# A selective state-space layer with a mixture of experts on 8 cores: GpSimd makes near state 15's input, a scan of R goes ahead of a copy of u, and GpSimd waits sooner for VectorE's inputs

## The chip, the cores and the metric

The kernel runs on 8 cores of one Trainium2 chip, one program on all of them. The metric is the device time of one execution, in microseconds, which the slowest core sets. The cores exchange nothing: each works on its own piece of a sequence and reads and writes its own memory.

## The reference

The input is x, 2 sequences of 2048 tokens of 256 channels. Two residual blocks follow each other, each behind a layer normalisation.

```python
x = x + attn(layernorm(x))
x = x + moe(layernorm(x))

# attn: a selective scan, 16 states for each channel
xc = silu(causal_conv(x, 4 taps) + conv_b)
delta = softplus(xc @ Wd.T + bd);  Bm = xc @ Wb.T;  Cm = xc @ Wc.T
h[t] = exp(A * delta[t]) * h[t-1] + delta[t] * xc[t] * Bm[t]      # for each channel and state
y[t] = sum over states of h[t] * Cm[t]
attn = (y * sigmoid(x @ Wg.T + bg)) @ Wo.T + bo

# moe: scores = sigmoid(x @ gate_w.T), the best 2 of 8 experts for each token,
# each expert down(relu(up(x)) ** 2), and a shared expert of the same form
```

## The kernel before

**Pieces.** A core has 512 tokens of its own and up to 1536 tokens ahead of them, from which it needs only the state at the border. Those lie in reverse order in three chunks of 512: chunk 0 (the part `near`), chunks 1 and 2 (the part `far`), and chunk 3 is the core's own (`own`). For the tokens ahead no scan is needed: with R the running sum of delta, counted away from the border, each state is the sum over tokens of exp(-A R) * u * B, where u = delta * xc.

**Units.** The work goes through 64 units q: near states n = 0 to 15 (q = n, both halves of the channels, 128 x 1024), far states (q = 16 + 2 n + h, one half h of the channels, 128 x 1024), and the 16 own states (q = 48 + n). Each unit has a decay, which ScalarE makes (`decay`, L977 and L981), an input u * B, and a step that joins the two. For near and far that step is `reduce` on VectorE (L1256 near, two instructions; L1259 far, one), a product with a sum over the tokens. For own it is a scan (L1274).

**Who makes the inputs.** The tables PE_INPUT and DVE_INPUT say it for each state, and what stands in neither is GpSimd's. TensorE multiplies u, turned to tokens by channels (`uT`), by a diagonal of B (L1594). VectorE (L1248 near, L1245 far) and GpSimd (L777 near, L774, L758 and L769 far) multiply u by a row of B that a DMA has spread over the partitions, in `Bb` or a free part of `xin`. An input or decay that lies in SBUF takes one of seven slots (`ring`, `pb_more`, `more_c`). The other operand of the unit lies in PSUM (`banks`).

**Order.** Every engine goes through the units in order. The table STEPS places the steps of the front part (normalise, turn, convolve, project, R, the copies) ahead of a given unit on a given engine. On VectorE at unit q come its steps, then the input of unit q + 1 if VectorE makes it, then `reduce(q)`. On GpSimd at unit q come its steps, the diagonals of B that are due (L724), then the input of q if it is GpSimd's. TURNS adds a wait ahead of some of GpSimd's inputs:

```python
if q in TURNS:
    pool.wait_ge(*input_of(TURNS[q]))   # GpSimd's input q waits until input TURNS[q] is made
```

**Steps around unit 15.** On VectorE, ahead of unit 14: R(2,0) (L1129), norm(3,1), which normalises two of the four tiles of chunk 3 (L1080, `xn<-xin,rstd,shift`), ut(2,0), which copies the turned u of chunk 2 out of PSUM (L1159, `uT<-banks`), and R(2,1) (L1132, `R<-one,R,delta`). Ahead of unit 16: the copy of the turned chunk 3 (L1137, `xoT<-banks`). On GpSimd: u(2,0) and u(2,1) (L738), and the first halves of far state 1's inputs (`early`, L758) in units 14 and 16; the second halves (L769) wait for a DMA. On TensorE ahead of unit 16: turn(3,0) (L1445), whose banks are those that ut(2,0) reads and whose operand comes from norm(3,1); then the inputs of units 16 and 17 (L1594), conv(3,0) and conv(3,1) (L1494), and the gate projections (L1552), whose bank the silu on ScalarE (L857) must have read.

Of the kernel before, what the change touches and what calls it, by code (L numbers as in the profile page):

```python
# [37 lines left out]


PE_INPUT = {'near': (3, 6, 9, 10, 13, 14), 'far': (0, 5, 7, 9, 10, 12, 13, 15), 'own': (0, 2, 3, 4, 5, 6, 7, 8, 9, 10, 11, 12, 13, 14, 15)}  # L40
DVE_INPUT = {'near': (0, 4, 8, 15), 'far': (3,), 'own': ()}
DIAG_ACT = {'near': (3, 6, 10), 'far': (0,), 'own': (0, 4, 5, 6, 7, 8, 9, 10, 12, 14, 15)}
SCALED = {'near': (4, 10), 'own': (11, 12, 14, 15)}
ACT_AHEAD = 1
# [12 lines left out]
WIDE_FROM = 3  # L57
BANK = {('br', 3, 0): 0, ('bt', 2, 0): 0, ('z', 3, 0): 0, ('z', 3, 1): 0, ('ut', 0, 0): 1, ('z', 1, 1): 0, ('bt', 3, 0): 1, ('bt', 1, 0): 1, ('conv', 1, 1): 3, ('conv', 2, 1): 1, ('ut', 1, 0): 0, ('z', 0, 0): 0, ('ut', 2, 0): 0, ('gate', 3, 1): 1, ('br', 1, 0): 1, ('z', 0, 1): 1, ('conv', 3, 0): 0, ('ut', 3, 0): 0, ('gate', 3, 0): 0, ('turn', 3, 0): 0, ('z', 2, 0): 0}
NEAR_SINGLE, NEAR_SBUF = 3, 0
TURNS = {2: 0, 7: 4, 12: 8, 20: 15, 24: 22, 25: 23}  # L60
R_Z = ((0, 0), (0, 1), (1, 0), (2, 0))
PE_CONV = ((0, 1), (1, 1), (2, 1), (3, 0), (3, 1))

# [51 lines left out]
        8: [("ut", 1, 0), ("R", 1, 1)],  # L115
        10: [("bt", 1, 0)],
        12: [("delta", 2, 0), ("delta", 2, 1)],
        14: [("R", 2, 0), ("norm", 3, 1), ("ut", 2, 0), ("R", 2, 1)],
        16: [("turn", 3, 0)],
        26: [("delta", 3, 0)],  # L120
        31: [("delta", 3, 1)],
# [39 lines left out]
def build(nc, x, small, rows, w_front, w_gate, w_tail, w_up, w_down, out, sizes):  # L161
# [22 lines left out]
    by_pe = [n in PE_INPUT[part] for part, n, h in units]  # L184
    maker = ["pe" if n in PE_INPUT[part] else "dve" if n in DVE_INPUT[part] else "pool" for part, n, h in units]
    by_dve = [(c, h) for c in range(OWN) for h in range(DH) if (c, h) not in PE_CONV]

    with ExitStack() as ctx:
# [280 lines left out]
        def input_of(q):  # L469

            return {"pe": input_pe, "pool": input_pool, "dve": input_dve}[maker[q]], sum(maker[i] == maker[q] for i in range(q + 1))
# [73 lines left out]
        def span(part):  # L545
            return {"near": (0, CH), "far": (CH, PRE), "own": (PRE, NCH * CH)}[part]

        def chunks(part):
            return range(span(part)[0] // CH, span(part)[1] // CH)
# [164 lines left out]
        def _(pool):  # L714
# [45 lines left out]
            def make_input(q):  # L760
                part, n, h = units[q]
                a, b = span(part)
                if q in TURNS:
                    pool.wait_ge(*input_of(TURNS[q]))
                for c in chunks(part):
# [1090 lines left out]
```

## Time and profile before

| what | value |
| --- | --- |
| median of 3 runs | 219.56 us (218.87 to 221.15) |
| the profiled execution | 218.71 us |
| its span, slowest of 8 cores | 216.9 us (215.3 to 216.9) |
| TensorE busy | 199.8 us, 92% of the span |
| VectorE busy | 180.0 us, 83% |
| ScalarE busy | 162.7 us, 75% |
| GpSimd busy | 108.7 us, 50% |

The span runs from the first to the last instruction of a core; the execution's time is 1.8 us longer than the slowest core's span. The busy time of an engine says little alone: which engine or transfer the others wait for changes from stage to stage. The profile page and the views named below are of core 6, one of the two slowest, except where another core is named. An instruction's duration in the trace includes time in which it had started and could not go on.

### The profile page before, as it was taken

The page shows a single profiled execution, that of the slowest core. Times are in us where ns is not written, and L with a number is a line of the kernel's source. Part 1 is how long each engine was busy: PE and PEld are TensorE (multiplying, and loading weights), DVE is VectorE, ACT ScalarE, POOL GpSimd, SP SyncE. Part 2 cuts the span into 40 slices and gives each one's busy share as a digit, 9 for nine tenths or more (in the row PEclk, how much of TensorE's full clock was granted, in tenths as well). Part 3 has the DMA queues.
Part 4 walks back from the last instruction along what each step waited for, and adds up shares of the span by engine and source line. Part 5 has one row for each costly group of instructions (what it writes and reads, how often), then busy time and mean ns, then how long its engine had stood idle before and what let it go on. Part 6 is the DMA issues. An engine that isn't in the chain of part 4 may idle for free.

```text
span 216.9 us, 3662 instructions; the slowest of 8 cores (215.3 to 216.9 us)
## 1 busy us (share of the span) xinstructions
PE 199.8 (92%) x1206; PEld 143.3 (66%) x1206; DVE 180.0 (83%) x355; ACT 162.7 (75%) x276; POOL 108.7 (50%) x74
## 2 busy tenths in 40 slices
PE   8999896998999799999989999999998869999993
PEld 3433333635755673377779889999997658966672
DVE  2884989997969999999878879999999645478883
ACT  2567859998984979999996899997781045398850
POOL 1220347195099069799999258989990000000000
PEclk9999999999999799999999999999999999999999
DMA  6928054992631474898030660091400000000003
GB/s 150 269 78 143 22 136 121 142 175 51 118 90 10 103 218 98 168 206 283 15 73 23 141 153 5 26 237 31 147 0 3 0 0 0 3 0 2 0 3 97
DMA packets 9731, 19.19 MB, mean 88 GB/s; under 512 B 1264, under 2 KB 3824, under 8 KB 9712
## 3 DMA queue, kind: packets, MB, share of 16 engines
q1 hardware_dynamic: 7840, 15.25, 28.3%
q0 software_dynamic: 1152, 3.15, 9.0%
q10 hardware_dynamic: 720, 0.55, 0.9%
q8 instruction: 10, 0.16, 0.3%
q14 instruction: 9, 0.07, 0.1%
HBM read 21.31 MB, written 0.79 MB: 102 GB/s over the span
## 4 chain that ended last, share of the span: by engine, by line
PE 69%; issue 7%; ACT 7%; DMA 6%; DVE 6%; POOL 2%; SPq 0%; DVEq 0%; POOLq 0%; ACTq 0%
PE banks L1594 23%; PE banks L1628 5%; PE banks L1505 5%; PE banks L1740 5%; PE banks L1648 4%; PE banks L1753 4%; PE banks L1445 3%; PE banks L1494 3%; PE banks L1730 3%; PE banks L1515 2%; PE banks L1723 2%; DMA xin<-x 2%; DMA bc_far<-bcT 2%; PE banks L1633 2%; ACT banks L977 2%
## 5 line engine op out<-in xcount | busy, mean ns | idle before, releaser
L1594 PEld LDWEIGHTS banks<-diag,uT 128*128 128x128 f32 x528 | 62.0, 194 | 6.5 <-DVE ring L1259 3.7
L1594 PE MATMUL banks<-diag,uT 128*128 128x128 f32 x528 | 64.1, 278 | 1.6 <-DVE ring L1259 1.6
L1259 DVE SCALAR_TENSOR_TENSOR ring<-banks,ring 128x1024 f32<-128x1024 f32 x23 | 27.3, 1219 | 2.7 <-PE banks L1594 2.7
L1274 DVE TENSOR_TENSOR_SCAN xin<-ring,h_first,banks 128x512 f32<-128x512 f32 (+1 forms) x22 | 25.4, 1209 | 0.3 <-issue 0.2
L1648 PE MATMUL banks<-still 128*128 128x512 bf16 x76 | 20.0, 408 | 1.4 <-DVE still L1053 1.1
L977 ACT ACTIVATE banks<-R,negA 128x1024 f32<-128x1024 f32 x16 | 17.7, 1112 | 4.6 <-DVE ring L1259 2.5
L981 ACT ACTIVATE ring<-delta_own,negA 128x512 f32<-128x512 f32 x30 | 19.6, 712 | 0.0
L1256 DVE SCALAR_TENSOR_TENSOR ring<-banks,ring 128x512 f32<-128x512 f32 x24 | 15.3, 683 | 1.9 <-POOL ring L777 1.8
L1423 DVE SCALAR_TENSOR_TENSOR u<-banks,share,u 128x256 f32<-128x256 f32 x30 | 13.0, 477 | 3.6 <-PE banks L1753 2.1
L1505 PE MATMUL banks<-xc,wf 128*128 128x512 f32 x32 | 15.9, 618 | 0.0
L958 ACT ACTIVATE diag<-ident,BT 128x128 f32<-128x128 f32 x48 | 15.1, 390 | 0.2
L724 POOL TENSOR_SCALAR_AFFINE_SELECT diag<-BT 128x512 f32<-128x512 f32 (+1 forms) x14 | 12.5, 901 | 5.4 <-PE banks L1594 5.4
L785 POOL TENSOR_TENSOR xn<-xin,xc 128x1024 f32<-128x1024 f32 x6 | 14.1, 2367 | 1.8 <-DVE xin L1274 1.8
L1648 PEld LDWEIGHTS banks<-still 128*128 128x128 bf16 x76 | 7.6, 105 | 10.3 <-issue 3.0
L738 POOL TENSOR_TENSOR u<-delta,xc 128x512 f32<-128x512 f32 x6 | 7.6, 1274 | 12.3 <-DVE delta L1116 12.2
L1034 ACT ACTIVATE xc<-banks 128x1024 bf16<-128x1024 f32 (+1 forms) x16 | 12.1, 806 | 2.2 <-PE banks L1740 2.1
L981 ACT ACTIVATE banks<-R,negA 128x512 f32<-128x512 f32 x20 | 12.8, 672 | 0.7 <-DVE R L1129 0.6
L774 POOL TENSOR_TENSOR ring<-u,Bb 128x1024 f32<-128x1024 f32 x5 | 11.8, 2378 | 1.2 <-DVE ring L1245 1.2
L1740 PE MATMUL banks<-xc,wuT 128*128 128x512 bf16 (+1 forms) x54 | 11.9, 355 | 0.0
L774 POOL TENSOR_TENSOR ring<-u,xin 128x1024 f32<-128x1024 f32 x5 | 11.8, 2382 | 0.0
L1753 PE MATMUL banks<-wdT,uT 128*128 128x256 bf16 x96 | 11.8, 273 | 0.0
L1753 PEld LDWEIGHTS banks<-wdT,uT 128*128 128x128 bf16 x96 | 9.4, 98 | 2.7 <-issue 0.2
(188 smaller groups left out, 413.1 us busy)
## 6 DMA issues: line engine op xcount, KB each, us to landing
xc<-bc_own SPq DMA_DIRECT2D x12, 256.0 KB, 6.1
Bb<-bc_far SPq DMA_DIRECT2D x4, 512.0 KB, 6.0
wdT<-w_down POOLq DMA_DIRECT2D x4, 384.0 KB, 8.0
wuT<-w_up POOLq DMA_DIRECT2D x4, 384.0 KB, 9.3
xin<-bc_far SPq DMA_DIRECT2D x3, 512.0 KB, 5.7
xin<-x SPq DMA_DIRECT2D x2, 512.0 KB, 9.5
Bb<-bc_near SPq DMA_DIRECT2D x2, 512.0 KB, 6.4
more_c<-bc_own SPq DMA_DIRECT2D x4, 256.0 KB, 5.3
```

The source lines that it names most:

```text
L774: g.tensor_tensor(sum_in_sbuf(q), u[:, h, a:b], row, ALU.mult).then_inc(input_pool, 1)
L958: last = s.activation(diag[:, d % DIAGS, k * P:(k + 1) * P], ident[:], ACT.Copy, scale=BT[:, a // P + k, n:n + 1])
L977: last = s.activation(dst, R[:, h, a:b], ACT.Exp, scale=negA[:, h, n:n + 1])
L981: last = s.activation(both(dst)[:, i], src, ACT.Exp, scale=negA[:, i, n:n + 1])
L1256: last = v.scalar_tensor_tensor(out=both(drop)[:, i], in0=both(keep)[:, i], scalar=1.0, in1=both(drop)[:, i], op0=ALU.mult, op1=ALU.mult, ...
L1259: last = v.scalar_tensor_tensor(out=drop, in0=keep, scalar=1.0, in1=drop, op0=ALU.mult, op1=ALU.mult, accum_out=acc[:, 1, h, n:n + 1])
L1274: last = v.tensor_tensor_scan(state(n)[:, h, part], both(dec)[:, h, part], both(inp)[:, h, part], first, ALU.mult, ALU.add)
L1505: last = t.matmul(result("z", c, o), WdT[:, h, o * P:(o + 1) * P], xc[:, c, h], start=False, stop=(h == DH - 1))
L1594: last = t.matmul(sum_in_psum(q)[:, col:col + P], uT[:, a // P + k, i * P:(i + 1) * P], diag[:, d % DIAGS, k * P:(k + 1) * P], start=True, ...
L1648: t.matmul(bank, still[:], still[:, 0:1].broadcast_to([P, CH]), start=start, stop=start, skip_group_check=True)
L1740: last = t.matmul(up_bank(j)[:, part], wuT[:, e, h, j * P:(j + 1) * P], xb[:, h, part], start=(h == 0), stop=(h == DH - 1))
L1753: last = t.matmul(down_tile(e, k), hq[:, e % 2, j, k * P:(k + 1) * P], wdT[:, e, j, :], start=(j == 0 and k == told[0]), stop=False, skip_ ...
```

## The change

Three tables are edited. Near state 15 leaves DVE_INPUT, so GpSimd makes its input (L777) in place of VectorE (L1248). On VectorE R(2,1) goes ahead of ut(2,0). And TURNS puts GpSimd's waits for VectorE's inputs 0, 4 and 8 ahead of GpSimd's inputs 1, 5 and 11, one GpSimd input sooner than 2, 7 and 12; the wait for input 15 goes.

```diff
-DVE_INPUT = {'near': (0, 4, 8, 15), 'far': (3,), 'own': ()}
+DVE_INPUT = {'near': (0, 4, 8), 'far': (3,), 'own': ()}
...
-TURNS = {2: 0, 7: 4, 12: 8, 20: 15, 24: 22, 25: 23}
+TURNS = {1: 0, 5: 4, 11: 8, 24: 22, 25: 23}
...
-        14: [("R", 2, 0), ("norm", 3, 1), ("ut", 2, 0), ("R", 2, 1)],
+        14: [("R", 2, 0), ("norm", 3, 1), ("R", 2, 1), ("ut", 2, 0)],
```

The rows of instructions of an engine, in its order, show where that lands; a row gives the line, the operation, what is written and read, and the semaphores waited for.

On VectorE ahead of units 14 and 15, from the second instruction of norm(3,1) to the copy of the turned chunk 3; `input_dve` and `input_pool` are the semaphores of the inputs of VectorE and GpSimd:

```order
 L1080 TENSOR_SCALAR xn<-xin,rstd,shift 128x256
+L1132 SCALAR_TENSOR_TENSOR R<-one,R,delta 128x512 [waits sums_made,delta_made]
 L1159 COPY uT<-banks 128x1024 [waits u_turned]
-L1132 SCALAR_TENSOR_TENSOR R<-one,R,delta 128x512 [waits sums_made,delta_made]
-L1248 TENSOR_TENSOR ring<-u,Bb 128x1024 [waits used,row_loaded0,u_made0]
-L1256 SCALAR_TENSOR_TENSOR ring,acc<-banks,ring 128x512 [waits input_pe,e_made]
-L1256 SCALAR_TENSOR_TENSOR ring,acc<-banks,ring 128x512
-L1256 SCALAR_TENSOR_TENSOR ring,acc<-banks,ring 128x512 [waits input_dve,e_made]
+L1256 SCALAR_TENSOR_TENSOR ring,acc<-banks,ring 128x512 [waits input_pe,e_made]
+L1256 SCALAR_TENSOR_TENSOR ring,acc<-banks,ring 128x512
+L1256 SCALAR_TENSOR_TENSOR ring,acc<-banks,ring 128x512 [waits input_pool,e_made]
```

One instruction leaves VectorE (L1248), and the scan of R changes places with the copy of u.

On GpSimd from u(2,0) to the second halves of far state 1's inputs:

```order
 L738 TENSOR_TENSOR u<-delta,xc 128x512 [waits delta_made]
 L758 TENSOR_TENSOR ring<-u,Bb 128x512 [waits used,early_loaded1,u_made1]
 L734 DMA wuT<-w_up 128x1536
 L738 TENSOR_TENSOR u<-delta,xc 128x512 [waits delta_made]
+L777 TENSOR_TENSOR ring<-u,Bb 128x1024 [waits used,row_loaded0,u_made0]
 L758 TENSOR_TENSOR pb_more<-u,Bb 128x512 [waits used,early_loaded1,u_made1]
 L769 TENSOR_TENSOR ring<-u,Bb 128x512 [waits row_loaded1,u_made2,u_made1]
 L769 TENSOR_TENSOR pb_more<-u,Bb 128x512 [waits row_loaded1,u_made2,u_made1]
```

State 15's input stands between u(2,1) and the early half of far state 1's second input.

On GpSimd at the start of the units, inputs 1 and 2, which follow u(0,0) and u(0,1):

```order
 L738 TENSOR_TENSOR u<-delta,xc 128x512 [waits delta_made] x2
-L777 TENSOR_TENSOR ring<-u,Bb 128x1024 [waits row_loaded1,u_made0]
-L777 TENSOR_TENSOR ring<-u,xin 128x1024 [waits row_loaded2,u_made0,input_dve]
+L777 TENSOR_TENSOR ring<-u,Bb 128x1024 [waits row_loaded1,u_made0,input_dve]
+L777 TENSOR_TENSOR ring<-u,xin 128x1024 [waits row_loaded2,u_made0]
 L734 DMA wdT<-w_down 128x1536
```

The wait for VectorE's first input stands one instruction earlier.

## Rows read from the trace of the kernel before

**Rows 1.** Spans of five of the eight cores, with the granted TensorE clock.
```profile
core 0: 216.8 us, clock 1.000
...
core 3: 215.3 us, clock 1.000
...
core 5: 216.0 us, clock 1.000
core 6: 216.9 us, clock 1.000
core 7: 216.9 us, clock 0.991
```

**Rows 2.** Chain of waits, core 6, 69 to 87 us: start, us, what.
```profile
74.02 1.12 DVE ring L1248
...
85.81 0.70 ACT xc L857
...
86.55 0.70 PE banks L1552
```

**Rows 3.** Timeline of VectorE, core 6: start, us, line, operation, operands, idle before.
```profile
69.11 2.27 DVE L1080 TENSOR_SCALAR xn<-xin,rstd,shift 128x256 f32<-128x256 f32 x2
71.60 1.22 DVE L1159 COPY uT<-banks 128x1024 f32<-128x1024 f32 x1 [0.22 <-PE banks L1445]
72.74 1.27 DVE L1132 TENSOR_TENSOR_SCAN R<-one,R,delta 128x512 f32<-128x512 f32 x1
73.93 1.20 DVE L1248 TENSOR_TENSOR ring<-u,Bb 128x1024 f32<-128x1024 f32 x1
...
77.49 1.22 DVE L1137 COPY xoT<-banks 128x1024 f32<-128x1024 f32 x1
78.63 1.21 DVE L1259 SCALAR_TENSOR_TENSOR ring<-banks,ring 128x1024 f32<-128x1024 f32 x1
```

**Rows 4.** Timeline of GpSimd, core 6: input 12, u(2,0), u(2,1), early, second half.
```profile
63.00 2.37 POOL L777 TENSOR_TENSOR pb_more<-u,xin 128x1024 f32<-128x1024 f32 x1
65.33 1.26 POOL L738 TENSOR_TENSOR u<-delta,xc 128x512 f32<-128x512 f32 x1
...
68.39 1.28 POOL L738 TENSOR_TENSOR u<-delta,xc 128x512 f32<-128x512 f32 x1
69.62 1.28 POOL L758 TENSOR_TENSOR pb_more<-u,Bb 128x512 f32<-128x512 f32 x1
76.44 1.28 POOL L769 TENSOR_TENSOR ring<-u,Bb 128x512 f32<-128x512 f32 x1 [5.55 <-DMA Bb<-bc_far]
```

**Rows 5.** Timeline of TensorE, core 6: turn(3,0), inputs 16 and 17, both convolutions.
```profile
72.93 1.06 PE L1445 MATMUL banks<-ident,xn 128*128 128x128 f32 x8 [1.36 <-DVE uT L1159]
74.09 2.02 PE L1594 MATMUL banks<-diag,uT 128*128 128x128 f32 x16
76.41 2.05 PE L1594 MATMUL banks<-diag,uT 128*128 128x128 f32 x16 [0.30 <-DVE ring L1256]
78.86 7.11 PE L1494 MATMUL banks<-xoT,gate 128*128 128x512 f32 x16 [0.40 <-DVE xoT L1137]
```

**Rows 6.** Tile xn, core 6, 60 to 80 us: least, median, greatest ns.
```profile
L1080 DVE TENSOR_SCALAR xn<-xin,rstd,shift x2: 402/1172/1943, 69.1 to 71.0; 128x256 f32<-128x256 f32 x2
```

**Rows 7.** The same of core 0.
```profile
L1080 DVE TENSOR_SCALAR xn<-xin,rstd,shift x2: 400/494/587, 68.6 to 69.1; 128x256 f32<-128x256 f32 x2
```

**Rows 8.** Timeline of core 0, 30 to 34 us: first inputs of GpSimd and VectorE.
```profile
30.47 2.42 POOL L777 TENSOR_TENSOR ring<-u,Bb 128x1024 f32<-128x1024 f32 x1 [5.70 <-DMA Bb<-bc_near]
30.59 3.38 DVE L1248 TENSOR_TENSOR ring<-u,Bb 128x1024 f32<-128x1024 f32 x1
```

**Rows 9.** Timeline of GpSimd, core 6: its input 1.
```profile
31.40 3.46 POOL L777 TENSOR_TENSOR ring<-u,Bb 128x1024 f32<-128x1024 f32 x1 [5.80 <-DMA Bb<-bc_near]
```

**Rows 10.** Timeline of TensorE, core 5: first gate projection.
```profile
85.42 1.99 PE L1552 MATMUL banks<-xoT,WgT 128*128 128x512 f32 x4 [0.59 <-ACT xc L857]
```

**Rows 11.** Timeline of TensorE, core 3: first gate projection.
```profile
85.38 1.99 PE L1552 MATMUL banks<-xoT,WgT 128*128 128x512 f32 x4 [0.59 <-ACT xc L857]
```

## The prediction

> **What bounds the kernel now.** I read the spans of the cores first. They lie within 1.6 us and the granted clock is full, or nearly, in all five rows [rows 1], so the clock explains nothing here. Then I read the chain of waits around unit 15, where the main edit lands. There the chain goes through VectorE (the input of state 15, L1248), over far units and decays to ScalarE's silu at 85.81 us, and to TensorE's gate projection at 86.55 [rows 2]. So the start of the gate is the point to which I carry every delay. Does a shift there reach the end? The cores answer. Cores 3 and 5 start the gate 1.17 and 1.13 us ahead of core 6, and end 1.6 and 0.9 us ahead of it [rows 1, 2, 10, 11]. That is about one to one: nothing behind the gate takes a microsecond back.
>
> The timeline of VectorE shows it without a gap from 71.60 us on: copy of u, scan of R, input 15, two reductions, copy of chunk 3 at 77.49, first far reduction at 78.63 [rows 3]. TensorE has some air in the same stretch: turn(3,0) starts 0.11 us behind the copy of u, and then waits 0.30 and 0.40 us for VectorE before input 17 and the convolutions [rows 5]. Last I looked at norm(3,1), the row ahead of this stretch, since it is what a GpSimd instruction nearby can touch: two equal instructions of which one takes 0.40 us and one 1.94 [rows 6].
>
> **Input 15 leaves VectorE.** That takes one instruction from a row without gaps: 73.93 us to the reduction behind it, 1.12 us in the chain [rows 2, 3]. With everything else equal VectorE is 1.1 to 1.2 us ahead at 77.49.
>
> **R ahead of the copy of u.** The two exchange places, so VectorE's sum is unchanged, but the copy starts behind the scan, 1.19 us later than it would (72.74 to 73.93 start to start [rows 3]). Who waits for R(2,1)? ScalarE's decay of unit 16, which comes behind other ScalarE work and is in no wait of this chain; I take its gain as nothing. Who waits for the copy? turn(3,0) on TensorE, and behind it units 16 and 17, the convolutions and the gate. The exchange would pay where VectorE idles ahead of the copy; that is 0.22 us in core 6 [rows 3].
>
> **Input 15 comes to GpSimd.** By the row of input 12 it costs 2.33 us start to start (63.00 to 65.33) and it stands between u(2,1) and the early half at 69.62 [rows 4]. GpSimd's own next step has cover: it waits 5.55 us for a DMA before 76.44, so 3.2 us are left over [rows 4]. What is not covered is VectorE. Norm(3,1) starts at 69.11 us, inside u(2,1) (68.39 to 69.67), and its first instruction takes 1.94 us against 0.40 alone, so it ends at 71.05, which is 0.15 us behind the end of the early half at 70.90 [rows 3, 4, 6]. It was held through both GpSimd instructions, not only the one in flight: 69.67 passed and it did not go on. Six of the eight cores read 1.92 to 1.95 there. Core 0, whose GpSimd is ahead, reads 0.59 [rows 7]. With a third instruction in this row without a gap, the hold ends 2.33 us later.
>
> The Trainium skill, "SBUF — State Buffer", section "Who interferes with whom", says that such VectorE instructions and GpSimd share a port pair, that the one issued first gets it for the whole instruction, and that the other blocks fully. The blocking agrees with the row. But one instruction's lock would have let norm(3,1) go at 69.67 and input 15 would then cost it nothing (the first rival); the trace has it held until 71.05.
>
> **The sum for core 6.** Norm(3,1) ends at 71.38 + 2.33 = 73.7. The scan of R follows, so the copy of u starts at 74.9 in place of 71.60 and ends at 76.1. turn(3,0) starts at 76.2 in place of 72.93. From there TensorE needs 1.16 us to input 16 (72.93 to 74.09), some 1.8 us for each of inputs 16 and 17 (2.02 and 2.05 with their modelled ends overlapping), and 7.11 for the convolutions [rows 5]: they start at 80.9, two microseconds later than now, and end at 88.1. The gate then starts at 88.1 in place of 86.55, **1.55 us later**. VectorE: the two reductions start 1.0 us later (2.2 us lost to the hold and the vanished gap, 1.2 won by the removed input), the copy of chunk 3 ends at 79.7, before 80.9, and is hidden. The reduction of unit 17, on which ScalarE's decays hang, waits for TensorE's input 17 and comes some 1.2 us later; the silu ends at 87.7, before 88.1, and is hidden too. So TensorE's row sets it, and the gain on VectorE is lost inside it.
>
> **Sooner turns.** In core 0 GpSimd's input 1 began at 30.47, 0.12 us ahead of VectorE's input 0, and held that for 3.38 us [rows 8], against 1.20 for the same instruction in [rows 3]: 2.2 us. With the wait moved to input 1 this cannot happen. How much of it reaches the end? Core 0 ends 0.8 and 1.5 us behind cores 5 and 3, core 7 0.9 and 1.6 behind them [rows 1]; I take 0.9 us for both, from the nearer ends, and keep 0 and 1.6 as the bounds. In core 6 VectorE came first and GpSimd's input took 3.46 us [rows 9]; there the wait costs GpSimd some 0.2 us, which its next wait for VectorE hides. So cores 0 and 7 gain, the others don't. The waits before inputs 5 and 11 meet inputs that are made anyway, within 0.2 us.
>
> **Over the cores.** The slowest core counts. Core 6 would end at 216.9 + 1.55 = 218.45. Core 7 would get 1.55 less 0.9, about 217.5. Cores like 0, whose GpSimd is done before VectorE comes, lose nothing at norm(3,1). For the profiled execution that gives 218.71 + 1.55 = 220.26. The median of the runs is 0.85 above that execution; added to it the sum is 221.1. But in some executions no core is late as core 6 is here and the slowest is one of the held ones, which get about 0.65. Between the two I take +1.3 on the median: **220.9 us**, with 220.2 to 221.6 as its own range.
>
> **Rivals.**
>
> No longer hold (faster). If VectorE gets its turn as soon as u(2,1) or the early half that it already met is over, norm(3,1) ends at 71.38 as now. Then the copy of u starts at 72.6, turn(3,0) at 73.9, the convolutions at 78.7, the gate at 85.8: 0.7 us earlier in core 6, and 1.6 in cores 0 and 7. For it: the removed 1.2 us are real and VectorE has no gap there. Against it: the held row, alike in six cores. About 218.8 us (218.0 to 219.1). The rule of the Trainium skill named above would make this one come out.
>
> The hold is broken halfway, behind input 15, or the slowest core is most often one that the turns relieve: a third to a half of the loss, 219.9 us.
>
> Rows late (clearly slower). Input 15 moves the start of a row's transfer for far state 3 and leaves GpSimd 3.2 us of cover ahead of the far inputs. If the spread rows of far states 1 and 2 come later than now by more than these, GpSimd's far inputs reach VectorE late and the reductions wait on top of the 1.55. Price: each microsecond beyond counts once, so 222.3 us with one. It decides from 3.2 us of lateness at 76.44; nothing in the rows shows such a lateness, only a wait that ends with a DMA.
>
> **How the numbers follow.** The forecast gets 0.60, the missing hold 0.22, the halfway case 0.11, the late rows 0.07. The range reaches down to the missing hold and up to the bound of the forecast with half of the spread of the runs: 218.3 to 222.0. 1% (2.2 us) is about what a measurement of this kernel can tell from no change. Only the late rows and the upper end of the forecast go beyond it: slower 0.14. Only the missing hold with all of the gain of the turns comes near it below: faster 0.06. Within 1%: 0.80.
>
> **What would show it.** In the timeline of the changed kernel the first instruction of norm(3,1) takes some 4.3 us in most cores, ending 0.15 us behind the early half on GpSimd. The copy of u starts near 75 us, turn(3,0) 0.1 behind it, the convolutions start right behind input 17 without a wait for `xoT`, and the gate starts near 88. Input 0 on VectorE takes 1.2 us in every core. I am wrong if norm(3,1) ends while GpSimd is still at input 15 or the early half, or if the cores' ends don't move with the start of the gate.

## The result and the profile after

The changed kernel took 221.95 us (median of 20 runs, 220.97 to 223.40) against 220.31 us for the kernel before (20 runs beside them). The ratio is **1.0094, 95% interval 1.0068 to 1.0120**: 0.9% slower, some 2 us. The forecast was 220.9 us against a median of 219.56, a ratio of 1.006: right in sign, below the interval in size. Ratios, and the columns "core" and "cores with a clock under 0.995" of the table below, leave out the runs in which one die was disturbed or which lay over 1.5% above the fastest of their kernel, while medians are of all runs.

The profiled execution took 221.01 us, its slowest core 219.2 (before: 218.71 and 216.9).

The spans of the cores, with the granted TensorE clock (before: [rows 1]):

```profile
core 3: 215.9 us, clock 0.992
core 4: 219.2 us, clock 0.984
core 5: 218.8 us, clock 0.984
core 6: 219.2 us, clock 0.984
core 7: 218.9 us, clock 0.991
```

The other three stand alike (218.4 to 218.8 us, 0.984 to 0.991). **No core has a full clock any more.** Before, one core of the eight was at 0.991 and the others at 0.997 or more. This is the line that I should have been afraid of.

VectorE around unit 15, core 6 (before: [rows 3]):

```profile
67.72 4.59 DVE L1080 TENSOR_SCALAR xn<-xin,rstd,shift 128x256 f32<-128x256 f32 x2
72.24 1.27 DVE L1132 TENSOR_TENSOR_SCAN R<-one,R,delta 128x512 f32<-128x512 f32 x1
73.43 1.19 DVE L1159 COPY uT<-banks 128x1024 f32<-128x1024 f32 x1
...
76.98 1.22 DVE L1137 COPY xoT<-banks 128x1024 f32<-128x1024 f32 x1
80.14 1.22 DVE L1259 SCALAR_TENSOR_TENSOR ring<-banks,ring 128x1024 f32<-128x1024 f32 x1 [1.94 <-PE banks L1594]
```

GpSimd beside it (before: [rows 4]):

```profile
67.01 1.29 POOL L738 TENSOR_TENSOR u<-delta,xc 128x512 f32<-128x512 f32 x1
68.24 2.36 POOL L777 TENSOR_TENSOR ring<-u,Bb 128x1024 f32<-128x1024 f32 x1
70.56 1.27 POOL L758 TENSOR_TENSOR pb_more<-u,Bb 128x512 f32<-128x512 f32 x1
75.47 1.28 POOL L769 TENSOR_TENSOR ring<-u,Bb 128x512 f32<-128x512 f32 x1 [3.64 <-DMA Bb<-bc_far]
```

Norm(3,1) takes 4.59 us where it took 2.27. It ends at 72.31, 0.5 us behind the end of the early half at 71.83 (70.56 + 1.27). VectorE has no idle time up to 76.98, and then waits 1.94 us for TensorE's input 16, which it did not do before.

TensorE in the same stretch (before: [rows 5]):

```profile
74.72 1.94 PE L1445 MATMUL banks<-ident,xn 128*128 128x128 f32 x8 [4.28 <-DVE uT L1159]
76.46 5.36 PE L1594 MATMUL banks<-diag,uT 128*128 128x128 f32 x32
81.66 7.04 PE L1494 MATMUL banks<-xoT,gate 128*128 128x512 f32 x16
88.71 0.70 PE L1552 MATMUL banks<-xoT,WgT 128*128 128x512 f32 x1
```

TensorE idles 4.28 us ahead of turn(3,0) (1.36 before), and turn(3,0) takes 1.94 us where it took 1.06. Stretches of 2 us say why. The columns are the stretch and its length, the busy time and the instructions of PE, PEld, DVE, ACT and POOL in it, then the granted clock as a share of full, the DMA share and GB/s:

```profile
70.00:72.00 2.00, 0.45 (x5) 0.21 (x2) 2.00 (x2) 2.00 (x7) 1.83 (x2) 1.00 0.28 67
72.00:74.00 2.00, 0.00 (x0) 0.00 (x0) 2.00 (x3) 2.00 (x6) 0.00 (x0) 0.76 0.47 125
74.00:76.00 2.00, 1.28 (x6) 1.31 (x7) 2.00 (x6) 2.00 (x3) 0.53 (x1) 0.50 1.02 344
76.00:78.00 2.00, 2.00 (x12) 2.00 (x11) 2.00 (x5) 1.02 (x2) 2.00 (x3) 0.50 0.58 186
78.00:80.00 2.00, 2.00 (x12) 2.00 (x12) 0.20 (x1) 0.28 (x1) 2.00 (x1) 0.54 0.43 131
80.00:82.00 2.00, 2.00 (x18) 1.85 (x17) 1.31 (x3) 0.53 (x1) 2.00 (x2) 1.00 0.41 135
```

TensorE did nothing from 72 to 74 us. The clock fell to 0.50 in that time and stayed there until 78 (0.54 in the stretch behind it): 1.2 GHz of the 2.4. So turn(3,0), input 16 and the start of input 17 ran at half speed: inputs 16 and 17 together take 5.36 us where they take 3.74 at the full clock (as in core 3 of keep_clock, below), 1.6 us more, beside 0.9 more for turn(3,0). From the start of turn(3,0) to the convolutions the kernel now takes 6.94 us (74.72 to 81.66); over the eight cores 5.8 to 7.2.

For all kernels below I use one number of the profile that the start-up of a core doesn't move: **the gate's start less the start of the core's first convolution step on VectorE** (L1098, 13.05 us in core 6 before). Before the change it is 73.5 us in six cores, alike to 0.05, and 74.3 and 74.4 in cores 0 and 7. The row that it is counted from, core 6 before:

```profile
13.05 0.55 DVE L1098 TENSOR_SCALAR u_own<-xpT,small_s 128x512 f32<-128x512 f32 x1
```

After the change it is 74.7 to 76.8, median 76.4.

### The profile page after: what moved, and what is told of

Same layout as the page of the kernel before. It is cut to its first block, busy times and chain, and to the rows that moved or that the text cites. A ratio compares the mean times of both kernels' runs of the same rounds, so it can differ in the third digit from the quotient of the medians.

```text
span 219.2 us, 3654 instructions; the slowest of 8 cores (215.9 to 219.2 us)
## 1 busy us (share of the span) xinstructions
PE 199.2 (91%) x1199; PEld 143.5 (65%) x1206; DVE 178.9 (82%) x354; ACT 162.9 (74%) x276; POOL 110.2 (50%) x75
## 4 chain that ended last, share of the span: by engine, by line
PE 64%; issue 9%; DVE 7%; POOL 6%; DMA 5%; ACT 5%; POOLq 2%; SPq 1%; DVEq 0%; ACTq 0%
PE banks L1594 21%; PE banks L1494 6%; PE banks L1505 5%; PE banks L1740 5%; PE banks L1753 4%; PE banks L1648 4%; PE banks L1445 3%; DMA xin<-bc_near 3%; PE banks L1628 3%; PE banks L1730 3%; DMA xin<-x 2%; PE banks L1723 2%; PE banks L1633 2%; PE banks L1682 2%; PE banks L1515 2%
## 5 line engine op out<-in xcount | busy, mean ns | idle before, releaser
L1648 PE MATMUL banks<-still 128*128 128x512 bf16 x72 | 18.9, 405 | 1.6 <-DVE still L1053 1.1
L1445 PE MATMUL banks<-ident,xn 128*128 128x128 f32 x32 | 6.0, 322 | 6.3 <-DVE uT L1159 4.4
L1740 PE MATMUL banks<-xc,wuT 128*128 128x512 bf16 (+1 forms) x51 | 11.2, 354 | 0.2
```

Source lines behind the costliest of these rows:

```text
L1648: t.matmul(bank, still[:], still[:, 0:1].broadcast_to([P, CH]), start=start, stop=start, skip_group_check=True)
L1740: last = t.matmul(up_bank(j)[:, part], wuT[:, e, h, j * P:(j + 1) * P], xb[:, h, part], start=(h == 0), stop=(h == DH - 1))
```

## The experiments

Each run's edit is against the changed kernel or the kernel before, as named. Ratios are to the kernel before on the same chip, whose median was 219.87 us beside turns_only, no_swap, keep_clock and late15, 219.34 beside changed_again, swap_only, early_first and late15_fill, and 219.75 beside the last two rows; "core" is the median over all cores and runs of the core's span, which scatters less than the slowest core's (the kernel before: 216.5 to 216.6 us in each set). The gate's column is from the eight cores of one profile each.

| kernel | ratio, 95% interval | median us | core, us | gate less first step, us | cores with a clock under 0.995 |
| --- | --- | --- | --- | --- | --- |
| changed | 1.0094 (1.0068 to 1.0120) | 221.95 | 219.1 | 74.7 to 76.8 | 100% |
| changed_again | 1.0085 (1.0057 to 1.0114) | 221.43 | 218.8 | 74.2 to 77.9 | 100% |
| turns_only | 0.9985 (0.9940 to 1.0030) | 220.83 | 216.1 | 73.5 to 74.1 | 14% |
| swap_only | 1.0052 (1.0012 to 1.0092) | 220.79 | 216.3 | 72.4 to 74.8 | 60% |
| no_swap | 1.0039 (1.0003 to 1.0075) | 220.64 | 217.4 | 72.6 to 75.9 | 92% |
| early_first | 1.0088 (1.0054 to 1.0122) | 221.62 | 218.9 | 75.3 to 77.9 | 100% |
| keep_clock | 1.0017 (0.9982 to 1.0052) | 220.21 | 216.9 | 73.9 to 75.2 | 0% |
| late15 | 0.9997 (0.9956 to 1.0037) | 219.58 | 216.1 | 72.4 to 75.0 | 67% |
| late15_fill | 1.0053 (1.0011 to 1.0096) | 221.11 | 215.0 | 72.4 to 72.7 | 3% |
| late15_fill2 | 0.9967 (0.9925 to 1.0010) | 219.44 | 215.4 | 72.4 to 75.8 | 9% |
| before_fill | 0.9953 (0.9909 to 0.9997) | 220.02 | 216.3 | 73.5 to 75.9 | 0% |

### The sooner turns alone

```diff
-TURNS = {2: 0, 7: 4, 12: 8, 20: 15, 24: 22, 25: 23}
+TURNS = {1: 0, 5: 4, 11: 8, 20: 15, 24: 22, 25: 23}
```

> The kernel before with the new TURNS alone (its wait for input 15 kept). If the sooner waits only keep GpSimd's input 1 from holding VectorE, input 0 on VectorE takes 1.2 us in every core, nothing near unit 15 changes, and the time is 0 to 0.9 us below before (ratio 0.996 to 1.000). If instead the sooner waits cost GpSimd time that reaches VectorE, they are part of the loss: 0.3 to 0.6 us above before.

The slowest core's time is unclear (the interval spans 1, and the plain median of all twelve runs, 220.83, is 1.0 us above the 219.87 beside it), the median core is 0.5 us shorter. VectorE's input 0 took 1.22 or 1.23 us in all 72 cores of the nine profiles with the sooner turns, the changed kernel's among them. In the three profiles without them (before, swap_only, before_fill) 7 of 24 cores were held, either in this input or in the convolution step ahead of it, and core 1 of swap_only shows it as [rows 8] does:

```profile
30.91 3.38 DVE L1248 TENSOR_TENSOR ring<-u,Bb 128x1024 f32<-128x1024 f32 x1
```

So this part does at input 0 what I said, and in the median core it is no part of the loss. For the slowest core that stays open, as the interval reaches up to 1.0030. In the profile of this run one core is far behind the others for another reason (core 2, 219.8 us against 215.8 to 216.4). TensorE there:

```profile
94.42 5.47 PE L1594 MATMUL banks<-diag,uT 128*128 128x128 f32 x32 [1.89 <-DVE ring L1259]
```

TensorE waited 1.89 us ahead of far state 5's inputs (0.21 in core 4 of the same run), and they took 5.47 us (3.84 in core 4). That is the same pattern, gap and then half speed, at a second place. GpSimd could start the second halves of far state 1 only at 79.48 us in this core, at 75.6 to 77.0 in the others. It comes back below.

### The exchange undone

```diff
-        14: [("R", 2, 0), ("norm", 3, 1), ("R", 2, 1), ("ut", 2, 0)],
+        14: [("R", 2, 0), ("norm", 3, 1), ("ut", 2, 0), ("R", 2, 1)],
```

> The changed kernel with R(2,1) behind the copy of u again. If the hold of norm(3,1) by three GpSimd instructions is the main cause, its first instruction still takes 4.2 us, the copy of u starts at its end, 1.2 us sooner than in the changed kernel, TensorE idles about 3.1 us ahead of turn(3,0), still sees the granted clock fall to half, and the time stays 0.4 to 1.2 us above before (ratio 1.002 to 1.006). If the exchange of R and the copy is the whole cause, the time is at or below before (ratio 0.993 to 1.000).

As the theory of the hold says: 1.0039. Norm(3,1) is held up to 4.58 us, the copy of u starts at its end, and TensorE's gap is 1.65 to 3.37 us. Core 3, timeline of TensorE:

```profile
74.29 1.94 PE L1445 MATMUL banks<-ident,xn 128*128 128x128 f32 x8 [3.15 <-DVE uT L1159]
76.03 5.64 PE L1594 MATMUL banks<-diag,uT 128*128 128x128 f32 x32
81.50 7.04 PE L1494 MATMUL banks<-xoT,gate 128*128 128x512 f32 x16
```

The exchange carries over half of the loss (1.7 us of the median core's 2.5, 0.0055 of the ratio's 0.0094), though it changes no engine's sum of work. The two edits don't add in the median core: input 15 and the sooner turns without the exchange cost it 0.8 us (217.4), the exchange alone nothing (the next run), all together 2.5.

### The exchange alone

```diff
-        14: [("R", 2, 0), ("norm", 3, 1), ("ut", 2, 0), ("R", 2, 1)],
+        14: [("R", 2, 0), ("norm", 3, 1), ("R", 2, 1), ("ut", 2, 0)],
```

(against the kernel before)

> The kernel before with R(2,1) ahead of the copy of u alone. If the exchange is no loss in itself as VectorE's sum is unchanged: same as before (0.998 to 1.002). If the copy's 1.2 us go on through TensorE: the gap ahead of turn(3,0) is about 2.4 us, TensorE's row to the convolutions starts 1.1 us later, the clock falls in some of the cores as in the run with the late input 15, and the time is 0.3 to 1.5 us above before (ratio 1.001 to 1.007).

The second alternative came: 1.0052. The cores fall into kinds. Where GpSimd was ahead and VectorE had idle time in front of the copy, the gate comes 1.1 us sooner (72.4). Where VectorE was held, the gap grows to 1.7 to 2.2 us. Of these cores the one that kept its clock, core 5, starts the gate 0.3 us sooner than before (73.2), so the later copy costs it nothing; those with a fallen clock lie between 0.2 sooner and 0.9 later, and core 0, which was held at the start too, at 74.8. The median core gains 0.2 us and the slowest loses. Two cores of one run, TensorE, core 5 and then core 3:

```profile
73.20 1.06 PE L1445 MATMUL banks<-ident,xn 128*128 128x128 f32 x8 [2.21 <-DVE uT L1159]
74.10 3.74 PE L1594 MATMUL banks<-diag,uT 128*128 128x128 f32 x32
```

```profile
71.98 1.74 PE L1445 MATMUL banks<-ident,xn 128*128 128x128 f32 x8 [1.72 <-DVE uT L1159]
73.51 4.74 PE L1594 MATMUL banks<-diag,uT 128*128 128x128 f32 x32
```

The longer gap kept its clock and the shorter one lost it. From the length of the gap alone I can't say which core will fall. In core 4, also behind a gap of 2.21 us, turn(3,0) still ran at the full clock (73.78, 1.06 us), and the fall came with TensorE at work:

```profile
73.00:75.00 2.00, 1.22 (x11) 1.25 (x12) 2.00 (x3) 2.00 (x6) 0.00 (x0) 1.00 0.01 3
75.00:77.00 2.00, 2.00 (x12) 2.00 (x11) 2.00 (x7) 2.00 (x3) 0.00 (x0) 0.53 0.81 102
```

### The early half ahead of input 15

```diff
-        15: [("u", 2, 1)],
-        16: [("early", 1, 1)],
+        15: [("u", 2, 1), ("early", 1, 1)],
```

> The changed kernel with the early half ahead of input 15 on GpSimd and no added wait. If VectorE is held as long as GpSimd's instructions follow without a gap, whatever they are, norm(3,1) is held 4.2 us here too, and the time is the changed kernel's (ratio 1.007 to 1.011). If it was input 15's place right behind u(2,1) that held it (the lock passes on only at some instructions), norm(3,1) ends with the early half, 2.3 us sooner, and the time is near before.

Held as long, and as slow: 1.0088. GpSimd and then VectorE, core 6:

```profile
67.68 1.29 POOL L738 TENSOR_TENSOR u<-delta,xc 128x512 f32<-128x512 f32 x1
68.91 1.28 POOL L758 TENSOR_TENSOR pb_more<-u,Bb 128x512 f32<-128x512 f32 x1
70.14 2.36 POOL L777 TENSOR_TENSOR ring<-u,Bb 128x1024 f32<-128x1024 f32 x1
```

```profile
68.41 4.58 DVE L1080 TENSOR_SCALAR xn<-xin,rstd,shift 128x256 f32<-128x256 f32 x2
```

The row ends at 72.50 and norm(3,1) at 72.99. The order within the row is of no account here; VectorE waits for the end of the whole row.

### The gap filled

```diff
+                if q == 16: slot_free(pe, q); fill(sum_in_psum(q)[:, 0:CH], 14)
                 for step, c, i in STEPS["pe"].get(q, ()):
```

The dummies write a bank that unit 16 overwrites.

> The changed kernel with 14 dummy matmuls (3 us, into the bank of unit 16, which that unit overwrites) on TensorE ahead of turn(3,0), in its gap. If the fallen clock is the term that the prediction lacked, no stretch between 72 and 80 us has a granted clock under 1, turn(3,0) takes 1.06 us, and turn(3,0) to the convolutions takes 4.8 us in place of 5.8 to 6.9: the time is 1 to 2 us below the changed kernel (ratio to before 1.001 to 1.005). If the clock costs nothing on the path, it is that of the changed kernel (1.009).

1.0017, which is 1.7 us below the changed kernel, and no core of any run was under 0.995. TensorE, core 3, and its clock in stretches of 2 us:

```profile
70.27 3.21 PE L1648 MATMUL banks<-still 128*128 128x512 bf16 x14
74.95 1.06 PE L1445 MATMUL banks<-ident,xn 128*128 128x128 f32 x8 [1.48 <-DVE uT L1159]
75.86 3.74 PE L1594 MATMUL banks<-diag,uT 128*128 128x128 f32 x32
79.43 7.04 PE L1494 MATMUL banks<-xoT,gate 128*128 128x512 f32 x16
86.49 0.70 PE L1552 MATMUL banks<-xoT,WgT 128*128 128x512 f32 x1
```

```profile
74.00:76.00 2.00, 1.04 (x10) 1.07 (x11) 2.00 (x6) 2.00 (x3) 0.97 (x1) 1.00 1.01 350
76.00:78.00 2.00, 2.00 (x21) 2.00 (x20) 2.00 (x7) 0.77 (x2) 2.00 (x3) 1.00 0.58 168
```

From turn(3,0) to the convolutions it takes 4.48 us in this core and 4.47 or 4.48 in all eight. This run shows the part of the loss that is lateness alone: the gate is at 74.7 us behind the first step (median of the cores), 1.2 later than before the change. The changed kernel's 76.4 is 1.7 later still, and that is the clock, which the dummies kept full.

### Input 15 behind R(2,1)

```diff
-        15: [("u", 2, 1)],
-        16: [("early", 1, 1)],
+        15: [("u", 2, 1), ("early", 1, 1)],
...
+                if q == 15: pool.wait_ge(sums_made.sem, sums_made.after(2))
                 if q in TURNS:
```

> The changed kernel, but GpSimd makes the early half ahead of input 15 and starts input 15 only when R(2,1) is made. If the hold is the cause, norm(3,1) is held as before the change (1.94 us), the copy of u starts near 1.0 us later than before the change, TensorE's gap ahead of turn(3,0) is about 2.4 us, and with the clock at full the gate starts 0.7 us earlier than before the change: 0.5 to 1.5 us below before (ratio 0.993 to 0.998). If the clock falls at such a gap too, the gate is 0.5 to 1 us later than that and the time is within 0.4 us of before. If the hold is not the cause, the time is that of the changed kernel (ratio 1.009).

Norm(3,1) is back at 2.26 us at most, and the time at that of the kernel before (0.9997). The hold is confirmed as a cause: this kernel differs from early_first in the added wait alone, and that one was at 1.0088. The clock is in the way of a gain: two thirds of the cores were under 0.995, and the gate lies between 72.4 and 75.0. GpSimd, core 4, then TensorE:

```profile
68.74 1.27 POOL L758 TENSOR_TENSOR pb_more<-u,Bb 128x512 f32<-128x512 f32 x1
71.77 2.36 POOL L777 TENSOR_TENSOR ring<-u,Bb 128x1024 f32<-128x1024 f32 x1 [1.76 <-DVE R L1132]
```

```profile
72.91 1.94 PE L1445 MATMUL banks<-ident,xn 128*128 128x128 f32 x8 [2.12 <-DVE uT L1159]
74.64 5.80 PE L1594 MATMUL banks<-diag,uT 128*128 128x128 f32 x32
```

### Both causes taken away

The edit of the section above and the fill with 6 dummies in place of 14.

> The changed kernel with input 15 behind the early half and behind R(2,1) on GpSimd, and 6 dummy matmuls (1.3 us) ahead of turn(3,0). If hold and clock are the two causes and nothing else, norm(3,1) is held 1.94 us at most, the clock stays full in all cores, turn(3,0) to the convolutions takes 4.5 us, the gate starts 0.9 us sooner than before the change for the same first convolution step, and the time is 0.5 to 1.8 us below before (ratio 0.992 to 0.998). If another cause is left (later rows, GpSimd's far inputs), it stays at or above before.

> The kernel with the late input 15 and 6 dummy matmuls once more, for more runs. The profile of its first run had every core at or above 0.998 and gates 1.1 us sooner than before the change. If what is won at the gate stays won, the median core span is 1.3 to 1.6 us below before and so is the time (0.993 to 0.995). If the sooner start of the far units meets rows of B that come when they come, TensorE waits ahead of far state 5's input in one core or another, the clock falls there, and the slowest core is no better than before (0.998 to 1.006) though the median core is.

At the gate both causes of the loss are gone: it starts 72.4 us behind the first step (72.42 to 72.67 in the eight cores of the first profile, 72.43 in the median of the second, where cores 0 and 1 are late with 73.8 and 75.8). That is 1.1 us sooner than in the kernel before. In the first profile TensorE now waits 0.2 to 0.6 us for the silu ahead of the gate, so the silu is what holds the gate next. The median core ends at 215.0 and 215.4 us, 1.2 to 1.5 us below the kernel before. But the time is the slowest core's, and that gave 1.0053 in the first set, from four runs whose plain median, 219.31, is that of the kernel before (219.34), and 0.9967 (0.9925 to 1.0010) in the second. One to three cores ended later than 219 us in seven of the ten runs of the first set and in three of the twelve of the second (7 of 31 and 8 of 23 runs of the kernel before beside them). I call it no better than the kernel before. A core that was held this way is core 1 of the second profile, which ended at 219.2 us while the others ended at 213.9 to 217.3. GpSimd, then TensorE:

```profile
71.62 2.37 POOL L777 TENSOR_TENSOR ring<-u,Bb 128x1024 f32<-128x1024 f32 x1 [1.76 <-DVE R L1132]
80.40 1.26 POOL L769 TENSOR_TENSOR ring<-u,Bb 128x512 f32<-128x512 f32 x1 [6.41 <-DMA Bb<-bc_far]
```

```profile
77.24 7.04 PE L1494 MATMUL banks<-xoT,gate 128*128 128x512 f32 x16
87.48 5.17 PE L1552 MATMUL banks<-xoT,WgT 128*128 128x512 f32 x8 [3.21 <-ACT xc L857]
```

The spread row of far state 1 came at 80.40 (76.44 in [rows 4]), so the far reductions, the decays behind them and the silu were late, TensorE waited 3.21 us for the gate's bank, and then ran the gate at the fallen clock (5.17 us where it takes 3.70). That core lost over 3 us. In this profile GpSimd starts the second halves at 74.9 to 80.4 us over the cores. The kernel before isn't free of this. Core 6 of before_fill (the next section), GpSimd and then TensorE:

```profile
80.13 1.27 POOL L769 TENSOR_TENSOR ring<-u,Bb 128x512 f32<-128x512 f32 x1 [10.12 <-DMA Bb<-bc_far]
```

```profile
87.23 3.70 PE L1552 MATMUL banks<-xoT,WgT 128*128 128x512 f32 x8 [1.54 <-ACT xc L857]
```

There a row as late makes TensorE wait 1.54 us, the clock stays full, and the core ends at 219.7. So of two cores with a row at 80 us the one that was ready sooner waited longer, and what it had won was gone. That this is what holds the slowest core in the other runs too is not shown; only these profiles were looked into.

### Dummies in the kernel before

The fill with 4 dummies, in the kernel before.

> The kernel before with 4 dummy matmuls (0.9 us) ahead of turn(3,0), in its gap of 1.36 us. If the dummies act only by the clock, which is full there in nearly all cores before the change, the time is within 0.3 us of before (0.9985 to 1.0015). If they gain or cost something by themselves, it shows here (0.5 us or more), and the gain of the changed kernel with 14 of them is not all the clock's.

The median core is 0.2 us below before. In the runs that the ratio counts no core was under 0.995 (22% in the kernel before beside it), in all twelve 8% were (23%). In a core that is not held the row from turn(3,0) on is as before the change. Timeline of TensorE, core 4 (before: [rows 5]):

```profile
72.33 1.06 PE L1445 MATMUL banks<-ident,xn 128*128 128x128 f32 x8 [0.49 <-DVE uT L1159]
73.49 2.02 PE L1594 MATMUL banks<-diag,uT 128*128 128x128 f32 x16
75.81 2.05 PE L1594 MATMUL banks<-diag,uT 128*128 128x128 f32 x16 [0.30 <-DVE ring L1256]
```

So the dummies don't shorten this row by themselves. The time speaks less plainly: the ratio, from seven runs, is 0.9953 (0.9909 to 0.9997), which is 1.0 us below before, as in the second alternative, while the median of all twelve, 220.02, is above before's 219.75. Whether 4 dummies gain something elsewhere stays open.

### The changed kernel once more

No edit; it ran beside swap_only, early_first and late15_fill, and measures the loss in a second set.

> The changed kernel once more, beside the others on one chip. Both theories: ratio to before 1.007 to 1.011, and again a granted clock under 1 in most cores with turn(3,0) 4 us or more behind TensorE's last work.

1.0085: the loss repeats. In its profile the gap ahead of turn(3,0) is 2.58 to 4.53 us, no core has a clock above 0.992, and from turn(3,0) to the convolutions it takes 5.9 to 7.2 us.

## Why the prediction was wrong in size

Up to the start of turn(3,0) the steps came as forecast. The term that was mis-sized is TensorE's row behind it.

**The hold of norm(3,1): right.** Forecast 4.60 us from its start to its end in core 6, measured 4.59. The rival in which the hold ends sooner is out in every profile, and with it what I drew from the rule of one instruction's lock in the Trainium skill, "SBUF — State Buffer", section "Who interferes with whom": blocking is there, but VectorE doesn't get its turn between GpSimd's instructions while they follow without a gap. early_first and late15 show both sides of that.

**The copy of u and turn(3,0): right.** Forecast 7.1 us from the start of norm(3,1) to that of turn(3,0), measured 7.00 (67.72 to 74.72).

**"From there TensorE needs 1.16 us to input 16, some 1.8 us for each of inputs 16 and 17": this step failed.** I took the durations of [rows 5] for a row that now stood behind a gap three times as long. Forecast 4.7 us from turn(3,0) to the convolutions (76.2 to 80.9), measured 6.94 in core 6 and 5.8 to 7.2 over the cores, as the clock had fallen to half in the gap. keep_clock gives the counter-proof: 4.47 or 4.48 us in all cores of its profile, and 1.7 us of the loss gone. I had dismissed the clock in the first paragraph because it was full; that told me what it did with a gap of 1.36 us, not what it would do with 4.28. Core 7 in [rows 1], at 0.991, was a hint, since its turn(3,0) took 1.93 us behind the common gap of 1.36, and I did not follow it. There the fall cost only 0.18 us up to the convolutions (6.11 against 5.93), since at the full clock TensorE waits for VectorE in this row.

**VectorE's and ScalarE's sides hidden, TensorE's row in front: right for VectorE, a tie for ScalarE.** The convolutions follow input 17 without a wait and the gate follows the convolutions (81.66 + 7.04 = 88.70). But the silu that it needs ran from 87.97 to 88.66, where I had 0.4 us between them. Both hang on the end of input 17, ScalarE's side through the far reductions and decays, so the lateness of TensorE's row reaches the gate by either.

**The sooner turns: right at the gate**, where the two held cores of the kernel before are 0.8 and 0.9 us behind the others and no core with the sooner turns is held at input 0. What they do to the slowest core's time is unclear.

**From the gate to the end one to one: right within a microsecond** (core 6 starts the gate 2.3 us behind core 3 and ends 3.3 behind it). Over kernels it is closer: against turns_only (73.5 at the gate, 216.1 for the core) keep_clock is 1.2 us later at the gate and 0.8 longer, the changed kernel 2.9 and 3.0. A late row of B breaks it.

**Over the cores: partly.** Against the kernel before the gate moved by 2.9 us in the median core and the core's span by 2.5 (the sooner turns give the 0.5), but the time by 1.6 to 2.1. I put the rest down to the slowest core of the kernel before, which can be one that something else has delayed (held at input 0, a late row, a fallen clock of its own), so that the change doesn't add fully; no run tests that. Put together: lateness +1.2 at the gate, clock +1.7, the turns -0.5 in the median core, and 0.4 to 0.9 less in the slowest. I had the first term with +1.55 for core 6 and nothing for the second. That the forecast came as near as it did is in part luck: of the 1.7 us that it lacked only a part reached the slowest core's time.

## What to carry to other kernels

Look for a VectorE instruction that a row of GpSimd instructions without a gap already holds. One more GpSimd instruction in that row cost it the whole 2.3 us here, though GpSimd had idle time to spare; an added wait on GpSimd, until VectorE was past it, took the cost away. When a forecast lengthens TensorE's idle time, don't price the matmuls behind it with durations taken from behind a short gap: ask what they take at the lower clock, and if there is a bank to write to, a few dummy matmuls in the gap are a cheap test. And look at the median core beside the slowest one: an edit can help the one and leave the other where a transfer holds it.

## What the runs showed of the hardware that I had not expected

- VectorE was held through two and through three GpSimd instructions that followed each other without a gap (1.94 and about 4.25 us for an instruction of 0.40), and went on 0.15 us behind the last.
- Of two cores of one run (swap_only), the one with a gap of 2.21 us ahead of turn(3,0) kept the full clock and the one with 1.72 lost it. In the changed kernel's two profiles, with gaps of 2.58 to 4.53 us, all sixteen cores lost it.
- The fall outlasted the gap: in core 6 the granted clock was 0.76 in the idle stretch from 72 to 74 us, 0.50 from 74 to 78 with TensorE at work again from 74.72, 0.54 from 78 to 80, and full from 80 on. In core 4 of swap_only it came only behind the gap: full until 75, with TensorE at work from 73.78, and 0.53 from 75 to 77.
